# Moving row maxima from columns to a row by DMA in a fused attention kernel

### Which function is being tuned?

```python
# x [8, 512, 256, 4], txt [8, 128, 256]; 8 batches, 640 tokens, width 256
h = einsum('bhid,oi,od->bho', x, tok_weighted_sum, tok_weight)
h = concatenate([h, txt], axis=1)

# attention, 16 heads of 64
y = layernorm(h)
Q, K, V = (einsum('btd,hkd->bthk', y, W) + b for W, b in ...)
scores = einsum('bqhk,bshk->bhqs', Q, K) / sqrt(64)
attn = softmax(scores, axis=-1)          # over the keys s
out_h = einsum('bhqs,bshk->bqhk', attn, V)
h = h + einsum('bqhk,hdk->bqd', out_h, W_O) + b_O

# feed-forward, width 768, 4-bit weights, 16-bit quantised activations
h = h + ffn(layernorm(h))
```

### What does the change do?

The maxima are scaled into a small [128, 2, 5] block in 16 bits, and two DMAs for each slot, on SP's queue, write it to partitions 0 and 64 of the row. The rows that the DMAs don't write are zeroed once. `max_row` of PE and `move_rows` of ACT go. So that the block of partition p is one run of the row, the maximum tiles take queries p * 5 + t in place of t * 128 + p: the stationary operand of `top_tile` is read in steps of five elements.

```diff
-        nm_cols = place("nm_cols", [128, TT, 128], F16)
+        nm16 = [place(f"nm16_{i}", [128, 2, TT], F16) for i in range(2)]
...
-        PROJ_USES = [("Q", 0), ("K", 0), ("Q", 1), ("K", 1), ("row", 0)]
+        PROJ_USES = [("Q", 0), ("K", 0), ("Q", 1), ("K", 1)]
...
-            if S + 1 < SLOTS:
-                PROJ_USES += [("row", S + 1)]
...
+            def move_rows(S):
+
+                if S >= 2:
+                    sp.wait_ge(score_ready, 10 * (S - 2) + 6)
+                sp.wait_ge(nm_ready, S + 1)
+                for h in range(2):
+                    sp.dma_start(nm_row[S % 2][64 * h:64 * h + 1, :], nm16[S % 2][:, h, :]).then_inc(nm_moved, 16)
+
+            sp.wait_ge(unit_ready, 4)
+            move_rows(0)
             sp.wait_ge(h_stored, 16 * LATE)
+            move_rows(1)
             for S in range(SLOTS - 1):
                 b, s = divmod(S, PAIRS)
                 spread(S)
+                if S + 2 < SLOTS:
+                    move_rows(S + 2)
...
-            def max_row(S):
-                pe.wait_ge(proj_free, n_proj["row", S])
-                pe.wait_ge(nm_ready, S + 1)
-                flat = proj.rearrange("p a n -> p (a n)")
-                for t in range(TT):
-                    last = mm(flat[:, t * 128:(t + 1) * 128], nm_cols[:, t, :], ident16[:, :], start=True, stop=True)
-                last.then_inc(proj_full, 1)
...
-                    last = mm(peak[:, h, :], QH[S % SETS][rows, t * 128:(t + 1) * 128], KH[S % SETS][rows, half * HT:(half + 1) * HT], start=True, stop=True)
+                    last = mm(peak[:, h, :], QH[S % SETS][rows, :].rearrange("p (q t) -> p t q", t=TT)[:, t, :], KH[S % SETS][rows, half * HT:(half + 1) * HT], start=True, stop=True)
...
                     if u == 0 and n == 3:
-                        pe.wait_ge(proj_free, n_proj["row", S] + 1)
+                        pe.wait_ge(nm_moved, 32 * (S + 1))
...
-                    if p == 4 and S + 1 < SLOTS:
-                        max_row(S + 1)
...
-            def move_rows(S):
-                act.wait_ge(proj_full, n_proj["row", S] + 1)
-                fn(nm_row[S % 2][:, :], proj.rearrange("p a n -> p (a n)")[:, 0:T], ACT.Copy).then_inc(proj_free, 1)
-
             def to_unit(S):
                 act.wait_ge(nmax_joined, S + 1)
-                if S:
-                    act.wait_ge(proj_full, n_proj["row", S - 1] + 1)
-                dst = nm_cols[:, :, :].rearrange("p t (h c) -> p t h c", h=2)[:, :, :, 0]
-                fn(dst, nmax_all[:, :].rearrange("p (t h) -> p t h", h=2), ACT.Copy, scale=1.0 / M_UNIT).then_inc(nm_ready, 1)
+                if S >= 2:
+                    act.wait_ge(nm_moved, 32 * (S - 1))
+                fn(nm16[S % 2][:, :, :].rearrange("p h t -> p t h"), nmax_all[:, :].rearrange("p (t h) -> p t h", h=2), ACT.Copy, scale=1.0 / M_UNIT).then_inc(nm_ready, 1)
...
-                    if p == 4 and S + 1 < SLOTS:
-                        move_rows(S + 1)
...
-            v.memset(nm_cols[:, :, :], 0.0).then_inc(unit_ready, 1)
+            for i in range(2):
+                v.memset(nm_row[i][:, :], 0.0).then_inc(unit_ready, 1)
```

More of the change, by code:

```diff
@@ L245, in build @@
         unit_zeroed, unit_ready, nmax_joined, nm_ready = sem("unit_zeroed"), sem("unit_ready"), sem("nmax_joined"), sem("nm_ready")
+        nm_moved = sem("nm_moved")
         last_out, last_added, last_turned, last_x_ready = sem("last_out"), sem("last_added"), sem("last_turned"), sem("last_x_ready")
@@ L729, in _ @@
             top_tile(1, 0)
-            pe.wait_ge(unit_ready, 3)
-            max_row(0)
+            pe.wait_ge(unit_ready, 4)
             top_tile(1, 1)
@@ L989, in _ @@
             to_unit(0)
-            move_rows(0)
             for S in range(SLOTS):
```

### Where does the old version spend its time?

One profiled execution on the slowest core, in us unless ns is written; L12 is line 12 of the kernel. 1 busy time (PEld: TensorE's weight loads), 2 busy tenths in 40 slices (PEclk: granted clock), 3 DMA queues, 4 the chain that ended last, 5 costly groups with the idle time before them and its releaser, 6 DMA issues.

```text
span 1983.1 us, 39626 instructions
## 1 busy us (share of the span) xinstructions
PE 1756.9 (89%) x14812; PEld 1018.5 (51%) x14812; DVE 1321.1 (67%) x2009; ACT 1146.6 (58%) x1785; POOL 1041.3 (53%) x717
## 2 busy tenths in 40 slices
PE   6998899999999999999999999999999879782079
PEld 5775444554554455455545545554554457541068
DVE  4696555567556755765675576567557566798976
ACT  0455566566656665666666666566666524797900
POOL 0044677666767666776666676667667600231000
PEclk8999999999999999999999999999999989896589
DMA  7340001000100100010010001001100100234623
GB/s 282 135 157 33 28 15 29 22 15 15 42 21 15 42 15 22 15 42 15 22 42 15 15 22 41 15 15 35 29 15 15 48 14 0 106 152 155 214 93 127
DMA packets 75552, 106.49 MB, mean 54 GB/s; under 512 B 26368, under 2 KB 50816, under 8 KB 75392
## 3 DMA queue, kind: packets, MB, share of 16 engines
q1 hardware_dynamic: 63280, 86.08, 13.5%
q10 hardware_dynamic: 10704, 12.99, 1.9%
q0 software_dynamic: 1408, 5.24, 0.8%
HBM read 72.17 MB, written 31.78 MB: 52 GB/s over the span
## 4 chain that ended last, share of the span: by engine, by line
PE 66%; issue 13%; ACT 10%; DVE 8%; ACTq 2%; POOL 1%; DMA 0%; SPq 0%; POOLq 0%; DVEq 0%
PE ps L570 16%; PE ps L584 15%; PE ps L526 10%; PE ps L604 5%; PE ps L613 5%; ACT probs L870 5%; PE ps L802 4%; PE ps L547 4%; PE ps L482 3%; ACT gq L1022 2%; PE ps L595 2%; DVE nmax L1236 2%; POOL psum_p L448 1%; ACT ubuf L1004 1%; PE ps L536 1%
## 5 line engine op out<-in xcount | busy, mean ns | idle before, releaser
L870 ACT ACTIVATE probs<-ps,sc 128x640 f32<-128x640 f32 x640 | 507.9, 794 | 502.6 <-PE ps L570 497.5
L1236 DVE TENSOR_REDUCE nmax<-ps 128x2 f32<-128x640 f32 x640 | 525.7, 821 | 334.0 <-PE ps L547 329.0
L448 POOL TENSOR_TENSOR psum_p<-psum_p,probs 128x640 f32<-128x640 f32 x384 | 614.0, 1599 | 242.3 <-ACT probs L870 227.1
L584 PE MATMUL ps<-probs,v_part 128*64 128x320 f32 x2560 | 415.7, 445 | 0.0
L448 POOL TENSOR_TENSOR psum_p<-probs 128x640 f32<-128x640 f32 x128 | 200.1, 1564 | 189.9 <-ACT probs L870 189.9
L584 PEld LDWEIGHTS ps<-probs,v_part 128*64 128x64 f32 x2560 | 155.3, 136 | 161.2 <-issue 75.7
L547 PE MATMUL ps<-KH,QH 64*128 64x320 f16 x1280 | 193.7, 299 | 28.1 <-DVE nmax L1236 27.7
L570 PE MATMUL ps<-QH,KL 64*128 64x320 f16 x1280 | 191.9, 297 | 0.0
L570 PE MATMUL ps<-QH,dk_hi 64*128 64x320 f16 x1024 | 159.0, 307 | 17.7 <-ACT probs L870 13.6
L570 PEld LDWEIGHTS ps<-QH,dk_hi 64*128 64x128 f16 x1024 | 49.1, 92 | 218.4 <-ACT probs L870 120.8
L802 PE MATMUL ps<-down_hi,oh 128*128 128x256 f16 x240 | 66.4, 277 | 100.5 <-DVE ol L1535 100.5
(11 more groups left out here) (212 smaller groups left out, 3359.8 us busy)
## 6 DMA issues: line engine op xcount, KB each, us to landing
inv_all<-inv_scratch SPq DMA_DIRECT2D x126, 160.0 KB, 3.0
xbuf<-x_t SPq DMA_DIRECT2D x32, 512.0 KB, 3.5
u_scratch<-ubuf SPq DMA_DIRECT2D x48, 320.0 KB, 2.2
uin<-u_scratch SPq DMA_DIRECT2D x30, 512.0 KB, 3.4
h_scratch<-h_all POOLq DMA_DIRECT2D x8, 640.0 KB, 3.9
h<-h_scratch SPq DMA_DIRECT2D x8, 640.0 KB, 4.3
h_scratch<-h SPq DMA_DIRECT2D x8, 640.0 KB, 4.0
hin<-h_scratch SPq DMA_DIRECT2D x10, 512.0 KB, 4.9
```

Source lines behind the costliest of these rows:

```text
L448: pool.tensor_tensor(dst, src, probs[:, N % RING, :, :], ALU.add).then_inc(sum_done, 1)
L584: last = mm(av[64 * h:64 * h + 64, :], v_part[S // 2 % 2][:, j, c:c + 64], probs[:, N % RING, h, :], start=j == 0, stop=j == TT - 1)
L870: fn(probs[:, N % RING, :, :], score, ACT.Exp, scale=S_SCORE).then_inc(prob_ready, 1)
L1236: v.tensor_reduce(nmax[:, S % 2, 2 * t:2 * t + 2, half], peak, op=ALU.max, axis=AX.X, negate=True).then_inc(top_free, 1)
```

### What were the times without the change?

| | |
|---|---|
| median of 3 runs | 1989.08 us (1987.76 to 1992.7) |
| the profiled execution, its own time | 1984.87 us |
| span of its profile | 1983.1 us |
| PE busy | 1756.9 us (89%) |
| DVE busy | 1321.1 us (67%) |
| ACT busy | 1146.6 us (58%) |
| POOL busy | 1041.3 us (53%) |
| PE busy from 250 to 1550 us | 1258.62 us of 1300 |
| granted TensorE clock there | 1.00 |
| chain that ended last | PE 66%, issue 13%, ACT 10%, DVE 8% |
| the 640 exponentials (L870) | 794 ns each |

### Faster or slower?

The edit cost 1.2% of the run time.

The changed kernel takes 2014.55 us (median of 4, 2011.78 to 2018.91) against 1990.21 us of the kernel before: ratio 1.0124, 95% interval 1.0101 to 1.0147. It is slower by about 24 us. The forecast was 1981 us, within 1964 to 2004, and faster as the likeliest.

The account below looks back on a forecast made before the run. The prediction took PE to bound the 64 slots: 26 us gained by the removal, some 17 us lost to waits for the row and 1 us to stepped loads, giving 1981 us, range 1964 to 2004.

Parts of the forecast that it names:

- What bounds the kernel: The 64 slots: PE, busy 1258.62 of 1300 us from 250 to 1550 us, so what leaves its list counts nearly in full.
- Taking out the five row matmuls and the wait for ACT's block: PE's list in each slot: 0.44 us of matmuls and part of a 0.48 us wait, taken as 0.4 us, 26 us in all.
- The wait for the row: Fourth pass of the scores: stalls of 0.6 us in a quarter of the slots, 0.15 us in others, some 17 us.
- just in time: First slot end: the second DMA lands some 2.7 us after ACT's block, against 2.8 us of room before the fourth pass.
- In short slots SP is held by the pair of DMAs for the inverted sums: Second slot end: SP held until 835.11, row lands near 837.7, fourth pass wants it near 837.1, a stall of 0.6 us.
- The stepped weight loads: Maximum tiles: weight loads in steps of five, 94 ns each, mostly hidden behind matmuls; unpriced, with 1 us put in the sum.
- The way to the slower side that I called the strongest: Maximum tiles: stepped loads hold each of 640 tiles 0.05 us longer, adding 32 us, ending near 2012 us; slower overall 0.26.

### Why was the prediction wrong?

The forecast was 1981 us, 8 or 9 us faster; measured were 2014.55 us against 1990.21, 24 us slower. The main cause is the wait for the row's DMA. The row of maxima, which ACT used to copy, is now written by two DMAs that can only start when the maxima are known, and in 62 of 64 slots PE's matmuls stand still until it has landed, 38.0 us in all (from start to start, the pass that reads the row begins 48 us late in all). With the scores reading the row of the slot before, so that nobody waits, and all else as changed, the kernel took 1975.36 us, a ratio of 0.9949 to the kernel before in place of 1.0124: the wait costs 1.75% of the time, 35 us.

Step by step:

- *What bounds the kernel: PE, in the 64 slots.* Right as to the place. The stage between the first and the last fourth pass grew from 1393.3 to 1419.5 us, and with the wait gone it is 1380.9 us.
- *Taking out the five row matmuls and the wait for ACT's block gives 0.4 us a slot, 26 us.* Too much. With both the wait and the stepped loads taken out it gave 14.5 us (10 to 19), 0.23 us a slot. I had taken the 0.44 us that the five row matmuls are shown with; but they overlap with their neighbours and filled a gap of PE's weight loads. Between the last value matmul and the next scores the time fell from 0.48 to 0.20 us. And where the 13.2 us that PE had waited for ACT's block went away, its waits for exponentials and maxima grew by 11.7.
- *The wait for the row takes 17 us: 0.15 us in most slots, 0.6 in a quarter of them.* This term failed most. I set 2.8 us of room between ACT's block and the pass that reads the row against a way of 2.7 us, and called it just in time. I saw the second DMA as the one that counts, but put its time to landing at 2 us; it is 2.8 (2.6 at least), while 32 runs of 40 bytes with the same 1.2 KB take 1.8. With the second issue 0.6 us after the first, the way is 3.4 us or more. So nearly every slot is late, 63 of 64 and not a quarter: 0.77 us in one slot end without value work, 0.50 us in one with it. The term measures 35 us in place of 17.
- *In short slots SP is held by the pair of DMAs for the inverted sums.* This failed too: in 62 of 64 slots the row's first DMA went out within 0.1 us of ACT's block, and in the other two 0.47 and 0.64 us after it. The way of the second DMA, its place behind the first and its landing, made the stall. With the second DMA on ACT's queue the delays of the pass fell from 48 to 16.6 us, and the kernel took 1997.02 us, ratio 1.0061. It is still slower than before; some delay is left, and ACT's own list has 32.4 us of new waits.
- *The stepped weight loads cost 1 us.* Small, as said, though more: a load takes 114 ns in place of 94, and put alone into the kernel before they cost 0.23% (0.10 to 0.36), 4.6 us. The way to the slower side that I called the strongest, 32 us from these loads, is not what happened, although its time of 2012 us is close to the measured one.

The sum with measured terms: -14.5 for the removal, +4.6 for the stepped loads, +35 for the wait, together +25 us; measured are +24 us. The first two were measured each by itself, and together (-10) they agree with the kernel that had the removal and the stepped loads but no wait, 10 us under the kernel before; the 35 us are the distance from that kernel to the changed one. The forecast sum was -26 + 1 + 17 = -8. Two terms carry most of the error, +18 from the wait and +11.5 from the removal; the stepped loads add 3.6.

### What carries over to other kernels?

When a DMA takes the place of a step by an engine, compare the whole way to its reader, issue of all DMAs in the queue plus landing, with the room that the trace shows. Take the landing from a DMA with the same count and size of runs; the same bytes are not enough. Here a room of 2.8 us against a way of 0.6 + 2.8 us was a stall in nearly every round, and only with scores that read the row of the slot before, which isn't theirs, was the kernel faster than before (1975.36 us). When you look for such a stall, measure from start to start of the passes: with the second DMA on ACT's queue the matmuls stood idle for only 4.6 us, while the passes that read the row were still 16.6 us late. What a removed group of matmuls gives is read from the distance between its neighbours' starts before and after, not from its own busy time.

### What did the runs show of the hardware?

- 128 runs of ten bytes between SBUF partitions land 2.8 us after issue; 32 runs of 40 bytes, 1.8 us. Bytes are the same. The sixteen packets that each DMA has beyond its runs are seen in the count of packets. The 128 runs go from 128 partitions to one, the 32 from one partition to 32. Whether the number of runs, their size or the direction makes the 1.0 us was not separated.
- One DMA of this kind takes 0.58 us to issue on SP's queue (half of 1.16) and 0.51 us on ACT's, and ACT's next copy starts only after it: 0.93 us after the small one in the slot read, in place of 0.11.
- A 16-bit stationary operand of 128 columns loads in 114 ns with a step of ten bytes, 94 ns without.
- An ACT copy of [128, 640] from PSUM took 1962 ns when its 16-bit results went to SBUF ten bytes apart, and 694 ns when they went side by side. That is 1.98 ns more for each element of a row, and put into the path of every slot, together with the stepped weight loads (0.23% by themselves), it made the kernel 3.1% slower.
